# Seven block products for two batches, and groups of two, in a float32 graph kernel on TensorE

### What is the reference?

```python
h = jnp.einsum('bnd,ed->bne', x, fc_in_w) + fc_in_b
alph = jax.nn.sigmoid(alpha_train)[:, None]
w_eff = w * jnp.clip(d, 0.0, 1.0) @ w.T
def euler_step(h, _):
    ax = jnp.einsum('nm,bmd->bnd', adj_mx, h)
    f = alph * 0.5 * (ax - h) + h @ w_eff - h + x0
    return (h + dt * f, None)
h, _ = jax.lax.scan(euler_step, h, None, length=8)      # dt = 1/8
x = _layernorm(x + h)
...
# second layer: x, x*s, x*s*s for adj (twice) and for the softmax's row sums, concatenated, times W
x = _layernorm(x + (out @ W + b))
```

### What was edited?

All groups have two batches (eight groups), so O1 and O2 move 256 columns each time. The first four batches keep y1 and y2 as they were. The other twelve are taken in six pairs: the x of two batches and the pair M, M² are cut into 2 x 2 blocks, and the four result blocks come from seven block products instead of eight ("Y"; each has two blocks of the contraction, 512 moving columns that are 256 of M and 256 of M², and three matmuls for the halves). Sums of blocks of M and M² are made once, those of x for each pair, on GpSimd, which also makes their low halves. ScalarE copies the first product out of PSUM, VectorE adds the others up in `full`, ScalarE makes the high halves of the four results and VectorE the low ones. GpSimd makes U's low halves as before, now 256 columns wide. Tiles share memory in other ways than before, and ORDER is a new list (left out here).

```diff
-    GB = 4
-    SIZES = (2, 4, 4, 4, 2)
+    GB = 2
+    SIZES = (GB,) * (B // GB)
...
+    STEPS7 = 7
+    T1, T2, T3, T4 = range(4)
+    X11, X12, X22, XS2, XS4, XS3, XS1 = range(7)
 
...
-        TA = [[sb(f"A{k}T_{part}", [P, NT, N], F32R) for part in ("hi", "lo")] for k in (1, 2, 3)]
+        pair12 = [sb(f"A12T_{part}", [P, NT, 2, 2, HALF], F32R) for part in ("hi", "lo")]
+        sums12 = [sb(f"sums_{part}", [P, 4, 2, 2, HALF], F32R) for part in ("hi", "lo")]
+        A3T = [sb(f"A3T_{part}", [P, NT, N], F32R) for part in ("hi", "lo")]
+        TA = [[part[:, :, :, k, :] for part in pair12] for k in range(2)]
         RC = [sb(f"R_{part}", [P, I3, J3 * D], F32R) for part in ("hi", "lo")]
...
+        x_in = sb("x_in", [P, RING, 2, 2 * D])
+        xt_in = sb("xt_in", [P, TRING, N])
+        x_ops = [sb(f"x_{part}", [P, 7, 2 * D], F32R) for part in ("hi", "lo")]
+        xs = [part[:, 0:4, :].rearrange("p (n a) c -> p n (a c)", n=2).rearrange("p n (t d) -> p n t d", t=NT)
+              for part in x_ops]
+        y0T = [sb(f"y0T_{part}", [P, 2, N], F32R) for part in ("hi", "lo")]
+        y12T = [sb(f"y12T_{part}", [P, 2, 2, N], F32R) for part in ("hi", "lo")]
+        yT = [y0T] + [[part[:, :, i, :] for part in y12T] for i in range(2)]
+        full = sb("full", [P, 4, 2, HALF])
+        Z01 = sb("Z01", [P, 2, NT, GB, D])
+        Z0, Z1 = Z01[:, 0, :, :, :], Z01[:, 1, :, :, :]
...
         def columns_of(g):
-            return slice(FIRST_SLOT[g] * D, (FIRST_SLOT[g] + SIZES[g]) * D + (0 if g else NV))
+            return slice(0, GB * D + (0 if g else NV))
...
+        RESULTS = ((0, 0, 0), (3, 1, 1), (2, 0, 1), (1, 1, 0))
+
+        def halves(row):
+            return row.rearrange("p (m n) -> p m n", m=2)
...
+        def block_of(j):
+
+            kh, mh = {T1: (0, 0), T2: (1, 1), T3: (0, 1), T4: (1, 0)}[j]
+            return full[:, 2 * kh:2 * kh + 2, mh, :]
+
+        def made7(p, count):
+
+            return 4 * (p - PLAIN // 2) + count
...
+            def pair_x(p):
+                a = 2 * p % RING
+                act.wait_ge(x_loaded[a], 16 * (2 * p // RING) + 16)
+                act.wait_ge(left_made, left_at[("Y", p - 1, STEPS7 - 1) if 2 * p > PLAIN else ("y2", PLAIN - 1)] + 1)
+                nc.scalar.activation(x_ops[0][:, X11:X12 + 1, :], x_in[:, a, :, :], ACT.Copy).then_inc(px_high, 1)
+                act.wait_ge(x_loaded[a + 1], 16 * (2 * p // RING) + 16)
+                nc.scalar.activation(x_ops[0][:, X22, :], x_in[:, a + 1, 1, :], ACT.Copy).then_inc(px_high, 1)
+
+            def pair_sums(p):
+                a = 2 * p % RING
+                act.wait_ge(px_sum, made7(p, 4))
+                nc.scalar.activation(x_ops[0][:, XS2:XS1 + 1, :], x_in[:, a:a + 2, :, :].rearrange("p n a c -> p (n a) c"),
+                                     ACT.Copy).then_inc(ps_high, 1)
...
+            def seven(p, step):
+                if step == 0:
+                    act.wait_ge(left_made, left_at[("Y", p, step)] + 1)
+                    if 2 * p == PLAIN:
+                        act.wait_ge(t_low, 8)
+                    else:
+                        act.wait_ge(y_low7, made7(p - 1, 1))
+                    nc.scalar.activation(full[:, 0, :, :], halves(left[left_at[("Y", p, step)] % 2][:, :]),
+                                         ACT.Copy).then_inc(y_snap, 1)
+
+            def seven_high(p, c):
+                slot, b, mh = RESULTS[c]
+                act.wait_ge(left_drained, left_at[("Y", p, (2, 4, 5, 6)[c])] + 1)
+                act.wait_ge(right_made, NT * (2 * p + b - 1))
...
+            def pair_x(p):
+
+                a = 2 * p % RING
+                x11, x12, x21, x22 = x_in[:, a, 0, :], x_in[:, a, 1, :], x_in[:, a + 1, 0, :], x_in[:, a + 1, 1, :]
+                pool.wait_ge(px_high, 2 * (p - PLAIN // 2) + 1)
+                nc.gpsimd.tensor_tensor(x_ops[1][:, X11:X12 + 1, :], x_in[:, a, :, :], f32(x_ops[0][:, X11:X12 + 1, :]),
+                                        ALU.subtract).then_inc(px_low, 1)
+                pool.wait_ge(px_high, 2 * (p - PLAIN // 2) + 2)
+                nc.gpsimd.tensor_tensor(x_ops[1][:, X22, :], x22, f32(x_ops[0][:, X22, :]),
+                                        ALU.subtract).then_inc(px_low, 1)
+                nc.gpsimd.tensor_tensor(x22, x21, x22, ALU.add).then_inc(px_sum, 1)
+                nc.gpsimd.tensor_tensor(x21, x11, x21, ALU.subtract).then_inc(px_sum, 1)
+                pool.wait_ge(px_sum, made7(p, 1))
+                nc.gpsimd.tensor_tensor(x11, x22, x11, ALU.subtract).then_inc(px_sum, 1)
+                pool.wait_ge(px_sum, made7(p, 3))
+                nc.gpsimd.tensor_tensor(x12, x12, x11, ALU.subtract).then_inc(px_sum, 1)
+
+            def pair_sums(p):
+                a = 2 * p % RING
+                pool.wait_ge(ps_high, p - PLAIN // 2 + 1)
+                nc.gpsimd.tensor_tensor(x_ops[1][:, XS2:XS1 + 1, :], x_in[:, a:a + 2, :, :].rearrange("p n a c -> p (n a) c"),
+                                        f32(x_ops[0][:, XS2:XS1 + 1, :]), ALU.subtract).then_inc(ps_low, 1)
+
+            def t_full_part(kh):
+
+                pool.wait_ge(t_low, 4)
+                pool.wait_ge(p_low, 2 * kh + 2)
+                rows = slice(2 * kh, 2 * kh + 2)
+                nc.gpsimd.tensor_tensor(full[:, rows, :, :], f32(pair12[0][:, rows, :, 1, :]),
+                                        f32(pair12[1][:, rows, :, 1, :]), ALU.add).then_inc(t_full, 1)
+
+            def t_sums(k):
+                b11, b22, b12, b21 = (block_of(j) for j in (T1, T2, T3, T4))
+                if k == 0:
+                    pool.wait_ge(at_low, NT)
+                else:
+                    pool.wait_ge(t_full, 2)
+                nc.gpsimd.tensor_tensor(b11, b12, b11, ALU.subtract).then_inc(t_sum, 1)
+                nc.gpsimd.tensor_tensor(b12, b22, b12, ALU.subtract).then_inc(t_sum, 1)
+                pool.wait_ge(t_sum, 4 * k + 1)
+                nc.gpsimd.tensor_tensor(b22, b22, b11, ALU.subtract).then_inc(t_sum, 1)
+                pool.wait_ge(t_sum, 4 * k + 3)
+                nc.gpsimd.tensor_tensor(b21, b21, b22, ALU.subtract).then_inc(t_sum, 1)
+
+            def t_split(k, j):
+                pool.wait_ge(t_high, 4 * k + j + 1)
+                nc.gpsimd.tensor_tensor(sums12[1][:, j, :, k, :], block_of(j), f32(sums12[0][:, j, :, k, :]),
+                                        ALU.subtract).then_inc(t_low, 1)
...
+            def seven(p, step):
+
+                if step == 0:
+                    return
+                at = left_at[("Y", p, step)]
+                dve.wait_ge(left_made, at + 1)
+                bank = halves(left[at % 2][:, :])
+                if step == 1:
+                    dve.wait_ge(y_snap, p - PLAIN // 2 + 1)
+                    v.tensor_tensor(full[:, 1, :, :], bank, full[:, 0, :, :], ALU.add).then_inc(left_drained, 2)
+                elif step == 2:
+                    v.tensor_tensor(full[:, 0, :, :], bank, full[:, 0, :, :], ALU.add).then_inc(left_drained, 1)
+                elif step == 3:
+                    dve.wait_ge(left_drained, left_at[("Y", p, 1)] + 1)
+                    v.tensor_tensor(full[:, 2, :, :], bank, full[:, 1, :, :], ALU.add).then_inc(left_drained, 1)
+                elif step == 4:
+                    dve.wait_ge(left_drained, left_at[("Y", p, 3)] + 1)
+                    v.tensor_tensor(full[:, 3, :, :], bank, full[:, 2, :, :], ALU.add)
+                    v.tensor_tensor(full[:, 1, :, :], bank, full[:, 1, :, :], ALU.add).then_inc(left_drained, 1)
+                elif step == 5:
+                    v.tensor_tensor(full[:, 2, :, :], bank, full[:, 2, :, :], ALU.add).then_inc(left_drained, 1)
+                else:
+                    dve.wait_ge(left_drained, left_at[("Y", p, 4)] + 1)
+                    v.tensor_tensor(full[:, 1, :, :], bank, full[:, 1, :, :], ALU.add).then_inc(left_drained, 1)
+
+            def seven_low(p, c):
+                slot, b, mh = RESULTS[c]
+                nodes = slice(mh * HALF, (mh + 1) * HALF)
+                dve.wait_ge(y_high7, made7(p, c + 1))
+                v.tensor_tensor(y12T[1][:, b, :, nodes], full[:, slot, :, :], f32(y12T[0][:, b, :, nodes]),
+                                ALU.subtract).then_inc(y_low7, 1)
...
+            def seven(p, step):
+
+                x_at, j, row, column = ((X11, None, 0, 0), (XS2, T2, 0, 0), (X12, None, 1, 0), (XS1, T1, 0, 0),
+                                        (XS3, T3, 0, 0), (XS4, None, 1, 1), (X22, T4, 0, 0))[step]
+                if step == 2 and left_at[("Y", p, 2)] == left_at[("Y", p, 0)] + 2:
+                    pe.wait_ge(y_snap, p - PLAIN // 2 + 1)
+                else:
+                    left_free(("Y", p, step))
+                if step == 0:
+                    pe.wait_ge(px_low, 2 * (p - PLAIN // 2) + 2)
+                if step == 1:
+                    pe.wait_ge(ps_low, p - PLAIN // 2 + 1)
+                    if 2 * p == PLAIN:
```

(124 more changed lines are left out.)

259 lines of the change are left out of this document (168 added, 91 removed), and 138 rows, old and new, of the table ORDER.

### What does the profiler show before the change?

One profiled execution on the slowest core, in us unless ns is written; L12 is line 12 of the kernel. 1 busy time (PEld: TensorE's weight loads), 2 busy tenths in 40 slices (PEclk: granted clock), 3 DMA queues, 4 the chain that ended last, 5 costly groups with the idle time before them and its releaser, 6 DMA issues.

```text
span 395.2 us, 6010 instructions
## 1 busy us (share of the span) xinstructions
PE 384.1 (97%) x2057; PEld 340.0 (86%) x2057; DVE 233.8 (59%) x696; ACT 179.5 (45%) x518; POOL 143.9 (36%) x161
## 2 busy tenths in 40 slices
PE   8999999999999999999999999999999999999981
PEld 4788979899989888898999888899998889899981
DVE  6966434453645885656455425477554346768796
ACT  4814422443354453353554225354544244545686
POOL 1332212331562575155155334124543541123522
PEclk9999999999999999999999999999999999999997
DMA  7900201010010000002022002010100000000111
GB/s 248 282 2 27 97 12 53 2 53 2 27 53 2 2 14 13 27 29 81 1 79 82 0 2 68 12 55 0 55 1 8 21 0 28 27 2 27 31 53 53
DMA packets 16373, 16.10 MB, mean 41 GB/s; under 512 B 1564, under 2 KB 11036, under 8 KB 16344
## 3 DMA queue, kind: packets, MB, share of 16 engines
q1 hardware_dynamic: 16056, 15.40, 12.4%
q10 hardware_dynamic: 288, 0.33, 0.2%
HBM read 11.53 MB, written 4.19 MB: 40 GB/s over the span
## 4 chain that ended last, share of the span: by engine, by line
PE 95%; DVE 2%; ACT 1%; issue 1%; DVEq 0%
PE left L323 15%; PE left L321 15%; PE left L322 15%; PE right_pair L321 9%; PE right_pair L323 9%; PE right_pair L322 9%; PE wide L321 4%; PE wide L323 4%; PE wide L322 4%; PE tail L323 2%; PE tail L322 2%; PE tail L321 2%; PE turn L1275 2%; PE wide L1074 1%; ACT late L615 1%
## 5 line engine op out<-in xcount | busy, mean ns | idle before, releaser
L697 POOL TENSOR_TENSOR adapt<-adapt 128x256 f32<-128x256 f32 x32 | 23.6, 739 | 83.2 <-ACT adapt L571 83.1
L668 POOL TENSOR_TENSOR y0T_lo<-xt_in,y0T_hi 128x512 fp32r<-128x512 f32 x16 | 20.8, 1297 | 51.6 <-ACT y0T_hi L502 51.6
L518 ACT ACTIVATE Z_hi<-right_pair 128x128 fp32r<-128x128 f32 x64 | 17.5, 273 | 39.5 <-PE right_pair L323 39.3
L675 POOL TENSOR_TENSOR U_lo<-Z,U_hi 128x512 fp32r<-128x512 f32 (+1 forms) x20 | 21.3, 1077 | 35.4 <-ACT U_hi L526 35.4
L657 POOL TENSOR_TENSOR x_lo<-x_in,x_hi 128x512 fp32r<-128x512 f32 x14 | 18.2, 1297 | 40.5 <-ACT x_hi L495 40.5
L571 ACT ACTIVATE adapt<-tail,a 128x256 f32<-128x256 f32 x60 | 25.0, 469 | 12.4 <-PE tail L323 12.3
L321 PE MATMUL left<-U_hi,A3T_hi 128*128 128x512 f32 (+2 forms) x80 | 28.5, 356 | 0.0
L903 DVE TENSOR_TENSOR y2T_lo<-left,y2T_hi 128x512 fp32r<-128x512 f32 x16 | 11.1, 692 | 29.0 <-ACT y2T_hi L507 29.0
L323 PE MATMUL left<-U_hi,A3T_lo 128*128 128x512 f32 (+2 forms) x80 | 28.1, 351 | 0.0
L323 PE MATMUL left<-Z_hi,A3T_lo 128*128 128x512 f32 (+2 forms) x80 | 28.0, 349 | 0.0
L321 PE MATMUL left<-Z_hi,A3T_hi 128*128 128x512 f32 (+2 forms) x80 | 27.9, 349 | 0.0
(11 more groups left out here) (271 smaller groups left out, 1212.9 us busy)
## 6 DMA issues: line engine op xcount, KB each, us to landing
xt_in<-in_xT SPq DMA_DIRECT2D x16, 256.0 KB, 2.9
x_in<-in_x SPq DMA_DIRECT2D x15, 256.0 KB, 3.3
out<-late SPq DMA_DIRECT2D x12, 256.0 KB, 2.4
Z<-in_adjT SPq DMA_DIRECT2D x4, 256.0 KB, 4.1
late<-in_adjP SPq DMA_DIRECT2D x4, 256.0 KB, 5.7
out<-late SPq DMA_DIRECT2D x8, 128.0 KB, 1.8
x_in<-in_x ACTq DMA_DIRECT2D x1, 256.0 KB, 3.2
gi_row<-in_alphaB SPq DMA_DIRECT2D x1, 256.0 KB, 5.0
```

The source lines that it names most:

```text
L668: nc.gpsimd.tensor_tensor(yT[0][1][:, n % 2, :], xt_in[:, n % GB, :], f32(yT[0][0][:, n % 2, :]), ALU.subtract).then_inc(xts_low, 1)
L675: nc.gpsimd.tensor_tensor(U[1][:, t, columns], flat(Z1[:, t, z, :]), f32(U[0][:, t, columns]), ALU.subtract).then_inc(u_low, 1)
L697: nc.gpsimd.tensor_tensor(parts[:, 0, :, :], parts[:, 0, :, :], parts[:, 1, :, :], ALU.add).then_inc(adapt_sum, 1)
```

### How fast was the old version?

| | before |
|---|---|
| median of 3 runs | 397.18 us |
| profiled execution, its own time | 396.97 us |
| span of the profile | 395.2 us |
| PE busy | 384.1 us (97%), 2057 matmuls |
| weight loads (PEld) busy | 340.0 us (86%) |
| DVE busy | 233.8 us (59%), 696 instructions |
| ACT busy | 179.5 us (45%), 518 instructions |
| POOL busy | 143.9 us (36%), 161 instructions |
| granted TensorE clock | 0.993 |

### What happened to the run time?

The edit cost 2.6% of the run time.

The changed kernel takes 407.24 us in the median (407.04 to 407.50, 4 runs), the kernel before 396.97 us (396.35 to 397.25): a ratio of 1.0261, 95% interval 1.0243 to 1.0279, 10.3 us slower. The forecast was 433 us. The granted TensorE clock is 0.993 in both profiles, so the clock doesn't make the difference.

What follows compares the result with a forecast made beforehand. TensorE was taken as the bound, busy 384.1 of 395.2 us. Seven products save 14.2 us, groups of two add 47, net +33 to 430 us; 3 us of new waits give 433 us, range 427 to 442 (8 in 10).

Steps and rivals of the forecast that it cites:

- TensorE bounds the kernel, and the sum is one of matmuls: Whole kernel: TensorE busy 384.1 of 395.2 us, 95% of the last chain, so every matmul added or removed counts in full.
- A matmul of 512 columns costs 0.395 to 0.397 us and one of 256 columns 0.280 us: O1 and O2 in groups of two: 288 matmuls (114 us) become 576 narrower ones (161 us), adding 47 us.
- Seven products for eight save 36 matmuls, 14.2 us: Block products of six pairs: 42 matmuls of 512 columns instead of 48 each, at 0.395 us, 14.2 us off.
- 3 us for new waits: Allowance for shared banks and chains of sums in pairs, and less other work between results and use in smaller groups.
- The other engines have room: GpSimd gets roughly 5 us per pair plus 26 us for M's sums, VectorE about 5 per pair; both stay under TensorE.
- The way to the other side: O1 and O2: if 256 columns took half of 0.397 us, only the seven-product saving remains, 383 us; faster given 0.03.

### Why was the prediction wrong?

The forecast was 433 us (427 to 442), slower with 96 chances in 100; the kernel went from 397.0 to 407.2 us. It is slower because TensorE's waits for other engines grew by 17.6 us, while its matmuls took 7.6 us less. The direction came true by luck, for another reason than the one given. (O1 and O2 are the two products with M³ of a group, R the mixing with the feature blocks. Pace is the time from the start of one matmul to the next where nothing holds TensorE up; what is over it is a wait.)

- **TensorE bounds the kernel, and the sum is one of matmuls.** Half true. TensorE was busy 384.1 of 395.2 us, but "busy" counted overlapping matmuls and short holes together: it rose by 1.1 us while the span rose by 10.3. The share of the chain on other engines, 5% before, was 20% after.

- **A matmul of 512 columns costs 0.395 to 0.397 us and one of 256 columns 0.280 us: this step failed.** Those are durations from start to end, and matmuls overlap. From start to start the traces show 0.234 us and 0.119 us. So groups of two cost 576 x 0.119 - 288 x 0.234 = 1.2 us of TensorE's time, not 47; in two kernels with groups of two and no block products the time at the pace was 1.2 and 1.3 us over that of the kernel before. The busy time by stretch could have told: from 20 to 200 us of the kernel before, TensorE was busy for 180 us with 963 matmuls, 0.187 us each, which is less than the duration of any shape in it.

```profile
20.00:60.00 40.00, 40.00 (x183) 32.69 (x182) 20.85 (x52) 13.19 (x27) 10.39 (x9) 1.00 0.10 34
60.00:100.00 40.00, 40.00 (x230) 37.14 (x229) 18.75 (x62) 15.38 (x47) 11.25 (x13) 1.00 0.09 27
100.00:150.00 50.00, 50.00 (x282) 44.93 (x281) 32.82 (x95) 22.79 (x64) 27.10 (x27) 1.00 0.06 19
150.00:200.00 50.00, 50.00 (x268) 45.07 (x268) 28.90 (x88) 22.38 (x65) 19.28 (x19) 1.00 0.14 45
```

  (Busy time by stretch of the kernel before: stretch, length, then TensorE's busy us and count.) The Trainium skill draws this line in TensorE: Matmul & The Clock Gate: its section on single matmul latency gives (398 + N) / 2.4 ns for one bf16 matmul alone at full clock, by estimate 379 and 273 ns for 512 and 256 columns, and its section on the back-to-back issue gap N / 2.4 + 2.5 ns for the isolated gap, by estimate 216 and 109 ns. The trace agrees in kind, with 395 and 280 ns for the one and 234 and 119 ns for the other. For a real stream of weight loads and matmuls that second section of the Trainium skill has about 131 ns at 512 columns; the stream measured here took 234 ns, and that decides.

- **Seven products for eight save 36 matmuls, 14.2 us.** The count was right, the price was wrong by the same step: 36 x 0.234 = 8.4 us. With the 1.2 us of the narrow matmuls that is a net saving of 7.2 us, and the traces show 7.6 us less time at the pace. By matmuls alone the changed kernel would have been faster, near 390 us.

- **3 us for new waits: this step failed too.** TensorE's waits grew by 17.6 us, from 12.8 to 30.4. This is the main cause of the outcome. The largest part, 8.5 us more than before, is at O2, on the way from O1 to O2: O1's last tile has to go through VectorE (0.43 us), ScalarE (0.43 us) and GpSimd (0.74 us) before O2 can take its fourth block, and the changed order puts O2 right behind O1 in six of its eight groups, where the kernel before set y2 of a batch, tiles of R or a piece of the second layer between them in all five. With those three operations cut to 16 of 256 columns in seven of the eight groups (most of U left out), and nothing else altered, the kernel took 401.1 us instead of 407.2, and the waits at O2 fell from 9.0 to 2.4 us. The second part is the side work of the seven products: cut to 8 or 16 of 256 columns for five of six pairs (most of their results left out), the kernel took 402.5 us. With both cuts it took 397.2 us, 0.14% over the kernel before (interval 0.05 to 0.24%).

- **The other engines have room.** By busy time they had: GpSimd rose by 55.5 us, close to the forecast of 56, VectorE by 49 us to 70% of the span. But room on average is no help where TensorE waits for one operation of a chain. The side work of the seven products comes between R and O1, between the products and, in GpSimd's queue, ahead of U's low halves; narrowing it gave 4.7 us.

- **The way to the other side, 383 us if 256 columns took half the time of 512.** Its premise was the true one (0.119 against 0.234 us), and the forecast argued it away with durations of narrow matmuls that overlap. Its 383 us price the saving of the seven products by durations too; by the pace, matmuls alone give 390 us. The time didn't follow, as 17.6 us of waits were not in it.

The two tries to put other work into the hole shortened the waits at O2 (from 9.0 to 4.3 and 4.2 us) but not the time: with two tiles of R between O1 and O2 the kernel took 410.2 us, with the seventh product there and the preparation of the next pair moved behind it 416.7 us, and the waits turned up at R, at the transposes and at O1. U's low halves on VectorE (0.42 us each instead of 0.74) gave 405.9 us. How much of the waits belongs to groups of two as such, and how much to this order, stays open: the two kernels with groups of two alone took 443.7 and 450.0 us with orders of their own, in which O1 waits for the low halves of y or for R. In the first of them, which has no side work but O2 right behind O1, groups 1 to 6 still wait 1.0 to 1.1 us each at O2; in the second, with y1 and y2 of a batch in between, 0.3 to 0.4 us. That speaks for the order as the reason why the way to O2 shows.

### What carries over to other kernels?

Price a matmul by the distance from its start to the next one's start in a dense stretch, not by its duration, and check the sum of a stretch against the stretch's length. Where a stage is cut into smaller pieces, compare the way through the other engines between two stages with what is ready beyond it, and look what the order puts in between. Here the way is 1.7 us and 1.1 us of matmuls are ready. In the kernel before the way of a group of four was longer, about 2.6 us by the sum of its three operations, against 2.1 us of matmuls (9 x 0.234), but other work stood in between (min, median and max in ns; 12 of the 20 are 512 columns wide):

```profile
L934 DVE TENSOR_TENSOR Z<-left,Z x20: 407/679/692, 82.4 to 370.4; 128x512 f32<-128x512 f32 x12, 128x256 f32<-128x256 f32 x8
L526 ACT ACTIVATE U_hi<-Z x20: 415/632/635, 82.8 to 370.8; 128x512 fp32r<-128x512 f32 x12, 128x256 fp32r<-128x256 f32 x8
L675 POOL TENSOR_TENSOR U_lo<-Z,U_hi x20: 737/1292/1312, 83.3 to 371.6; 128x512 fp32r<-128x512 f32 x12, 128x256 fp32r<-128x256 f32 x8
```

Work put into one hole comes from another place: ask what it did there.

### What did the runs show of the hardware?

At a granted clock of 1.0 a matmul's duration in the profile is longer than its pace by nearly the same time at every width: 0.395 against 0.234 us at 512 columns, 0.336 against 0.175 at 384, 0.280 against 0.119 at 256, 0.16 us each time. After a wait TensorE loses a little more than the wait: behind a hole in O2 of the changed kernel the first matmul of 256 columns lasted 0.39 us instead of 0.28, and the next started 0.23 us after it instead of 0.12, so the hole cost 0.11 us more than it shows. Most other holes of that trace show about 0.1 us too. At a granted clock of 0.50 (1.2 GHz), behind a hole of 3.6 us in the first kernel with groups of two alone, matmuls of 512 columns started 0.43 us apart and lasted 0.63 us.
